# Four network layers over 25,000 edges: the target's factor in the edge weights, the attention's reciprocal later, the layer norm's products on VectorE

**Profile.** The page is one execution under the profiler, slowest core; times in us unless marked ns, Lnnn a source line. Parts: engine busy times, 40 slices in busy tenths (PEclk is TensorE's granted clock), DMA queues, the critical chain, the costliest instruction groups (busy, mean ns, idle before and its releaser), DMA issues.

```text
span 2749.8 us, 22499 instructions
## 1 busy us (share of the span) xinstructions
PE 970.3 (35%) x5713; PEld 684.1 (25%) x5713; DVE 1744.6 (63%) x3728; ACT 459.3 (17%) x931; POOL 1934.2 (70%) x2016
## 2 busy tenths in 40 slices
PE   0360000011158487777633333332132024433331
PEld 0350000011147354444322222221022012221221
DVE  4200000288869387778878888888788858866752
ACT  0120000000026233333211111111221101111100
POOL 6777777777734677777457776776777557777776
PEclk9985555555558788888855555555555556766665
DMA  5980000011102111111022222222122200000000
GB/s 112 208 265 10 2 2 2 9 15 14 15 9 33 55 32 36 36 36 36 23 53 64 60 58 64 57 64 62 33 51 52 42 9 8 7 7 7 8 8 9
DMA packets 191198, 115.06 MB, mean 42 GB/s; under 512 B 143281, under 2 KB 170690, under 8 KB 191105
## 3 DMA queue, kind: packets, MB, share of 16 engines
q1 hardware_dynamic: 128897, 92.70, 12.3%
q0 software_dynamic: 56448, 21.37, 5.6%
q10 hardware_dynamic: 5760, 0.02, 0.1%
HBM read 70.36 MB, written 48.83 MB: 43 GB/s over the span
## 4 chain that ended last, share of the span: by engine, by line
POOL 47%; issue 22%; DVE 18%; POOLq 5%; DVEq 4%; ACT 2%; PE 2%; DMA 1%; SPq 0%; ACTq 0%
POOL Z L442 26%; POOL P L442 7%; POOL aug L468 7%; POOL out L557 7%; DVEq L793 4%; POOLq L507 1%; DVE turned_ L919 1%; DVE banks L1234 1%; DVE banks L1244 1%; DVE msg L941 1%; DVE wide L1263 1%; DVE dsum L1232 1%; DVE dsum L1250 1%; DVE dvar L1238 1%; DVE msg L1330 1%
## 5 line engine op out<-in xcount | busy, mean ns | idle before, releaser
L442 POOL DMA_INDIRECT P<-tab_o,i_safe x392 | 387.1, 987 | 150.1 <-issue 122.7
L442 POOL DMA_INDIRECT Z<-tab_o,i_ptr x196 | 205.6, 1049 | 97.6 <-issue 59.5
L442 POOL DMA_INDIRECT Z<-tab_b,i_ptr x196 | 203.1, 1036 | 66.5 <-issue 62.0
L442 POOL DMA_INDIRECT P<-tab_r,i_safe x196 | 192.1, 980 | 71.5 <-issue 61.1
L557 POOL DMA_INDIRECT out<-P,i_out x196 | 196.8, 1004 | 59.7 <-issue 59.7
L442 POOL DMA_INDIRECT Z<-aug,i_src x196 | 192.6, 982 | 63.1 <-issue 61.1
L442 POOL DMA_INDIRECT Z<-x,i_dst x196 | 186.8, 953 | 68.3 <-issue 61.7
L1421 PE MATMUL banks<-wide 128*32 128x33 f32 x784 | 45.7, 244 | 532.0 <-DVE wide L1046 532.0
L468 POOL DMA_INDIRECT aug<-trow,i_aug x196 | 190.0, 969 | 61.1 <-issue 61.1
L1020 DVE TENSOR_TENSOR sw<-scal,Z 128x14 f32<-128x14 f32 x14 | 2.8, 199 | 340.1 <-DMA Z<-aug,i_src 340.1
L1518 PE MATMUL bank<-idn,dx 128*128 128x128 f32 x200 | 52.5, 427 | 402.3 <-DMA dx<-x 402.3
(11 more groups left out here) (295 smaller groups left out, 3207.0 us busy)
## 6 DMA issues: line engine op xcount, KB each, us to landing
aug<-wide SPq DMA_DIRECT2D x31, 450.0 KB
dx<-x SPq DMA_DIRECT2D x40, 320.0 KB, 3.1
out<-wide SPq DMA_DIRECT2D x40, 320.0 KB, 2.2
wide<-x SPq DMA_DIRECT2D x31, 400.0 KB
wide<-etype SPq DMA_DIRECT2D x13, 896.0 KB, 5.0
tab_o<-P SPq DMA_DIRECT2D x28, 224.0 KB, 2.0
P<-tab_o,i_safe POOLq DMA_INDIRECT x392, 2.4
Z<-x,i_dst POOLq DMA_INDIRECT x196
```

Of the source, the lines that this page charges most:

```text
L442: nc.gpsimd.indirect_dma_start(to(t), None, table, bass.IndirectOffsetOnAxis(ap=index[:, c, t:t + 1], axis=0), bounds_check=limit, oob_is_ ...
```

**Old kernel.**

- median of 3 (lowest to highest): 2746.66 us (2746.39 to 2748.49)
- the profiled execution: time, span: 2751.52 us, 2749.8 us
- GpSimd (POOL) busy: 1934.2 us, 70%
- VectorE (DVE) busy: 1744.6 us, 63%
- TensorE matmul (PE) / ScalarE (ACT) busy: 970.3 us, 35% / 459.3 us, 17%
- chain that ended last: POOL 47%, issue 22%, DVE 18%
- mean granted TensorE clock: 0.633 of full speed

**Task.**

```python
edge_index = jnp.stack([src, dst])
x = _layernorm(x + _L0_gnn_ref(x, src, dst, edge_weight, W, b, gamma, beta))        # GCN, batch norm, relu
x = _layernorm(x + _L1_gnn_ref(x, ..., src, dst, edge_type_86))                     # relations with attention
x = _layernorm(x + _L2_gnn_ref(x, edge_index, edge_weight))                         # three propagations
x = _layernorm(x + _L3_gnn_ref(x, edge_index, edge_weight1, edge_attr_3, edge_attr_5, W))
# L0: norm = dinv[src] * w * dinv[dst];  h = segment_sum((x @ W)[src] * norm, dst) + self loop + b
# L1: a = tanh(relu(<x_hat, y_hat> / sqrt(32)));  nei = segment_sum(a * sum_b c[b] * (h[src] @ basis[b]), dst)
# L2: norm = dis[src] * w * dis[dst]
#     three times: out = clip(0.9 * segment_sum(norm * out[src], dst) + 0.1 * y, 0, 1)
# L3: messages from Clebsch-Gordan products of features and edge attributes, summed per target
```

**Change tried.**

`dinv` and `dis` are multiplied by the edge weight once, for all pairs. The edge's factor then holds both ends' roots, so the product of the run sums with `dinv` (in `a_round`) and with `dis` (in `o_round`) goes away; the last transpose of `a_round` writes `P` itself in place of PSUM. The reciprocal of the attention stage moves behind the run sum's output, the addition and the next pair's dot products, and on GpSimd `scale_r` is written ahead of the next `center_r`. In the layer norm of layer 0 the final product moves from GpSimd to VectorE, with `layer_norm` in place of `center_b`, and GpSimd adds all carried heads in one go before it. One of two buffers of the centred values goes away with it.

```diff
--- before.py
+++ after.py
@@ -168,8 +168,6 @@
         carry = sb("carry", [128, 2])
         y, yc = (sb(n, [128, 2 * PT, D]) for n in ("y", "yc"))
         ysum, yvar, ystd, yr = (sb(n, [128, 2 * PT]) for n in ("ysum", "yvar", "ystd", "yr"))
-        yc_b = (yc, wide[:, 2 * PAIR:2 * PAIR + 2 * PT * D].rearrange("p (t f) -> p t f", f=D))
-        yr_b = (yr, sb("yr2", [128, 2 * PT]))
         sw = sb("sw", [128, PT])
         lost = sb("lost", [128, 2, PT])
         own_sum, own_var, own_std, own_r = (sb(n, [128, PT]) for n in ("own_sum", "own_var", "own_std", "own_r"))
@@ -474,26 +472,14 @@
                 landed("A", c)
                 gather("A", aug[0:N], i_src, c, lambda t: Z[:, c, t, 0:AUG])
 
-            def complete(c):
-
-                if c < PAIRS - 1:
-                    carry_of = gl[:, 0, c].unsqueeze(1).broadcast_to([128, PT, D])
-                    nc.gpsimd.tensor_tensor(msg[:, :, :], over(later[:, c]), carry_of, ALU.mult)
-                    pool.drain()
-                    nc.gpsimd.tensor_tensor(P[:, c], P[:, c], msg[:, :, :], ALU.add).then_inc(pair_added, 1)
-                    pool.drain()
-                elif c < PAIRS:
-                    pool.sem_inc(pair_added, 1)
-
             pool.wait_ge(heads_kept, 1)
-            for c in range(4):
-                complete(c)
-            for c in range(PAIRS):
-                pool.wait_ge(root_b, c + 1)
-                by_side = yr_b[c % RING][:, :].rearrange("p (t h) -> p t h", h=2).unsqueeze(3).broadcast_to([128, PT, 2, D])
-                nc.gpsimd.tensor_tensor(Z[:, c, :, SRC:].rearrange("p t (h f) -> p t h f", f=D), paired(yc_b[c % RING]), by_side,
-                                        ALU.mult).then_inc(stored["B"], 1)
-                complete(c + 4)
+            for c in range(PAIRS - 1):
+                carry_of = gl[:, 0, c].unsqueeze(1).broadcast_to([128, PT, D])
+                nc.gpsimd.tensor_tensor(msg[:, :, :], over(later[:, c]), carry_of, ALU.mult)
+                pool.drain()
+                nc.gpsimd.tensor_tensor(P[:, c], P[:, c], msg[:, :, :], ALU.add).then_inc(pair_added, 1)
+                pool.drain()
+            pool.sem_inc(pair_added, 1)
             for q in range(2):
                 pool.wait_ge(tabled["B"][q], 16 * PAIRS // 2)
             def gather_r(c):
@@ -535,10 +521,12 @@
             for c in range(AHEAD):
                 gather_r(c)
             for c in range(PAIRS - 1):
+                if c:
+                    scale_r(c - 1)
                 center_r(c)
                 if c + AHEAD < PAIRS:
                     gather_r(c + AHEAD)
-                scale_r(c)
+            scale_r(PAIRS - 2)
             for name, prev, table in (("O1", "R", tab_r), ("O2", "O1", tab_o1), ("O3", "O2", tab_o2)):
                 for q in range(2):
                     pool.wait_ge(tabled[prev][q], 16 * PAIRS // 2)
@@ -601,7 +589,7 @@
             act.wait_ge(spread_in, 1)
             nc.scalar.activation(st[:, 4], st[:, 3], ACT.Sqrt, bias=eps[:, 0:1]).then_inc(spread_out, 1)
 
-            def root(name, c, n=2 * PT, yc=yc):
+            def root(name, c, n=2 * PT):
                 for h in range(2):
                     hold(act, centered[name], 2 * c + h + 1)
                     e = slice(h * n // 2, (h + 1) * n // 2)
@@ -640,7 +628,7 @@
                         leave_b(c + 1)
                     if not last(c + 2):
                         fetch_b(c + 2)
-                    root("B", c, 2 * PT, yc_b[j])
+                    root("B", c)
             rounds(act, b_round)
 
 
@@ -895,11 +883,12 @@
             v.tensor_copy(trow[:, :, :, 3], dinv[:, :, :])
             v.tensor_copy(trow[:, :, :, 1], dis[:, :, :]).then_inc(rows_ready, 1)
             settle()
-            v.tensor_scalar(dis[:, :, :], dis[:, :, :], ALPHA, None, ALU.mult)
-            v.tensor_scalar(dinv[:, :, :], dinv[:, :, :], -1.0, None, ALU.mult)
-            settle()
+            v.scalar_tensor_tensor(dis[:, :, :], dis[:, :, :], ALPHA, weight, ALU.mult, ALU.mult)
+            v.scalar_tensor_tensor(endinv[:, :, :], endinv[:, :, :], -1.0, dinv[:, :, :], ALU.mult, ALU.mult)
+            settle()
+            v.scalar_tensor_tensor(dinv[:, :, :], dinv[:, :, :], -1.0, weight, ALU.mult, ALU.mult)
             for c in range(PAIRS - 1):
-                v.scalar_tensor_tensor(later[:, c], home[:, c], PAIR * (c + 1) - 0.5, dinv[:, c], ALU.is_gt, ALU.mult)
+                v.tensor_scalar(later[:, c], home[:, c], PAIR * (c + 1) - 0.5, None, ALU.is_gt)
 
 
             for k in range(6):
@@ -1010,15 +999,15 @@
                     e = slice(h * BLOCK, (h + 1) * BLOCK)
                     v.scalar_tensor_tensor(afm[:, e], two(onward, c)[:, e], back[:, h:h + 1], afm[:, e], ALU.mult, ALU.add)
                 settle()
-                v.transpose(flat(am), afm)
+                v.transpose(flat(P[:, c]), afm)
                 settle()
 
             def a_round(r):
                 for j in range(RING):
                     c = RING * r + j
                     hold(dve, gathered["A"][j], GATHER * (r + 1))
-                    v.tensor_tensor(sw[:, :], col(weight, c), extra(c, 3), ALU.mult)
-                    v.tensor_tensor(col(norm2, c), col(weight, c), extra(c, 1), ALU.mult)
+                    v.tensor_tensor(sw[:, :], col(dinv, c), extra(c, 3), ALU.mult)
+                    v.tensor_tensor(col(norm2, c), col(dis, c), extra(c, 1), ALU.mult)
                     v.tensor_copy(col(i_ptr, c), extra(c, 0))
                     v.tensor_scalar(lost[:, 0], extra(c, 0), float(ROWS * BLOCK - 1), None, ALU.is_gt)
                     v.tensor_tensor(lost[:, 1], trow[:, at(c), :, 0].rearrange("p c t -> p (c t)"), extra(c, 0), ALU.subtract)
@@ -1036,13 +1025,10 @@
                     back_in_blocks(c)
                     back_over_blocks(c)
                     back_out(c)
-                    v.tensor_tensor(msg2[:, :, :], am, over(col(dinv, c)), ALU.mult)
-                    settle()
-                    v.tensor_copy(chunk(P, c), msg2[:, :, :])
                     hold(dve, gram_used, c)
-                    v.tensor_copy(gr[:, 0, :, 1:], msg2[:, :, :])
+                    v.tensor_copy(gr[:, 0, :, 1:], P[:, c])
                     v.tensor_copy(gr[:, 1, :, 1:], chunk(Z, c, DST))
-                    v.tensor_tensor(gl[:, 0], msg2[:, :, :], over(col(ends, c)), ALU.mult)
+                    v.tensor_tensor(gl[:, 0], P[:, c], over(col(ends, c)), ALU.mult)
                     v.tensor_tensor(gl[:, 1], chunk(Z, c, DST), over(col(minus, c)), ALU.mult).then_inc(gram_set, 1)
                     settle()
             for r in range(ROUNDS):
@@ -1102,6 +1088,8 @@
                     op = v.tensor_reduce(yvar[:, e], yq[:, e], AX.X, ALU.add)
                 op.then_inc(var_set[name], 1)
 
+                if name == "B" and not last(c + 1):
+                    normalise(c + 1)
                 hold(dve, std_set[name], c + 1)
                 v.reciprocal(yr[:, 0:n], ystd[:, 0:n])
                 settle()
@@ -1118,33 +1106,14 @@
                                            bank[2 + h][:, 0:PT * D].rearrange("p (t h f) -> p t h f", h=2, f=D), 0.0,
                                            both(c)[:, TILES * h:TILES * (h + 1)], ALU.max, ALU.add).then_inc(bn_used, 1)
 
-            def center_b(c, j):
-
-                w = yc_b[j]
-                v.tensor_reduce(ysum[:, :], y[:, :], AX.X, ALU.add)
-                settle()
-                v.tensor_scalar(ysum[:, :], ysum[:, :], 1.0 / D, None, ALU.mult)
-                settle()
-                if c >= 2:
-                    dve.wait_ge(stored["B"], c - 1)
-                for h in range(2):
-                    e = slice(h * PT, (h + 1) * PT)
-                    v.tensor_tensor(w[:, e], y[:, e], over(ysum[:, e]), ALU.subtract).then_inc(centered["B"], 1)
-                for h in range(2):
-                    e = slice(h * PT, (h + 1) * PT)
-                    dve.wait_ge(squared["B"], 2 * c + h + 1)
-                    op = v.tensor_reduce(yvar[:, e], yq[:, e], AX.X, ALU.add)
-                op.then_inc(var_set["B"], 1)
-                if not last(c + 1):
-                    normalise(c + 1)
-                dve.wait_ge(std_set["B"], c + 1)
-                v.reciprocal(yr_b[j][:, :], ystd[:, :]).then_inc(root_b, 1)
-                settle()
-
+            def b_round(r):
+                for j in range(RING):
+                    c = RING * r + j
+                    layer_norm("B", c, both(c)).then_inc(stored["B"], 1)
+                    settle()
             normalise(0)
             settle()
-            for c in range(PAIRS):
-                center_b(c, c % RING)
+            rounds(dve, b_round)
 
             def basis(name, c, j, n, xb_set, xb_used):
 
@@ -1173,6 +1142,12 @@
                 settle()
                 v.tensor_scalar(att[:, 0], att[:, 2], float(D ** -0.5), 0.0, ALU.mult, ALU.max).then_inc(dot_set, 1)
 
+            def invert(c):
+
```

(15 more changed lines are left out.)

**Predicted.** VectorE or GpSimd was taken to bound each stage, so savings add: 1.0 + 0 + 5.5 + 2.3 + 0.7 + 10.5 = 20 us off 2746.7, giving 2726.5 us, 8 in 10 within 2718 to 2736.

**Outcome.** Change in run time: -0.96%.

The changed kernel takes 2721.72 us (median of 4, 2719.76 to 2723.44) against 2747.57 us before (median of 4): 25.8 us less, ratio 0.9904, 95% interval 0.9887 to 0.9921. Its profiled execution took 2721.50 us, with a span of 2719.7 us.

The account below looks back on a forecast made before the run.

Parts of the forecast that it names:

- Third propagation layer: Layer three: VectorE's own, GpSimd done 20 us earlier; 14 pairs each lose a multiplication and its drain, 10.5 us.
- First and second layer: Propagation layers: layer one loses only VectorE's lag and the last pair's share, 2.3 us; layer two, waiting for gathers, 0.7 us.
- Attention stage: GpSimd bounds most pairs; work moved before the root's wait gains two pairs 6 us together, less 0.7 us: 5.5 us.
- the scaling that starts later: End of the attention stage: the final scaling now starts later and takes 0.7 us off the two pairs' gain.
- Layer norm of layer 0: After the batch norm: less contention in later pairs against VectorE's new product, about 1.2 us, and packed carry additions; zero.
- The route by which the kernel could have become slower: Layer norm: centring and product both slowed, every pair 9 us, costing 26 us, 2753 us; slower by over 0.2%: 0.02.
- Preparation stage: Only the last pair is exposed; it loses a product and a copy: 1.0 us.
- Output stage: The last stage, said to be untouched by the change; no term in the sum.

**Why the prediction was nearly right, term by term.**

The forecast was 2726.5 us, 20 us less than before; measured were 25.8 us less. The main cause is the multiplication that left the propagation layers: with it alone taken out the kernel took 2732.5 us, 14.3 us less than before, and 9.9 us of that came in the third layer, the only one that VectorE bounds.

**Third propagation layer, 10.5 us forecast.** Right: 294.7 to 284.5 us in the changed kernel, 10.2 us or 0.73 us for each of the 14 pairs, the product of 625 ns and its drain. VectorE takes up the last pair 22.4 us after the last gather starts before, and still 14.0 us after, so VectorE's work is the length. Last gather and last pair, timelines of GpSimd and VectorE, before and then after:

```profile
2181.70 0.98 POOL L442 DMA_INDIRECT P<-tab_o,i_safe  x1 [0.30 <-issue]
2204.09 0.62 DVE L1319 TENSOR_TENSOR msg<-P,norm 128x448 f32<-128x448 f32 x1
...
2165.63 1.03 POOL L440 DMA_INDIRECT P<-tab_o,i_safe  x1 [0.30 <-issue]
2179.64 0.62 DVE L1293 TENSOR_TENSOR msg<-P,norm 128x448 f32<-128x448 f32 x1
```

**First and second layer, 2.3 and 0.7 us.** Right in kind, that only VectorE's lag behind the last gather and the last pair's own share come off: they gave 3.3 and 0.3 us (2.4 and 0.8 with the multiplication alone taken out). For layer one the forecast's own figures give more than its 2.3 us: a lag of 1649.6 - 1644.4 - 2.5 = 2.7 us and 0.7 us for the last pair are 3.4 us. In the trace VectorE took up the last pair 5.2 us after the last gather's start before and 2.3 us after, 2.9 us less, while the gathers lasted 0.5 us longer. The same 14 multiplications that brought 10 us in layer three bring 3 here, as the 196 gathers take 252 us whatever VectorE does, and VectorE now waits 9.6 us for them where it waited for none.

**Attention stage, 5.5 us.** The mechanism, that only the last two pairs gain, was right and the term too small: 7.2 us in the changed kernel, 6.7 us with the reciprocal moved alone. Pairs stay 32.4 us apart while GpSimd has gathers to issue, with or without the wait of VectorE. (That figure is no constant: with the fold in the preparation stage alone, and this stage's code as before, five pairs came 31.2 to 31.4 us apart.) At the end the start of pair 12 came 3.4 us sooner against the stage's own start, the distance from pair 12 to pair 13 fell from 31.6 to 29.1 us, and the last pair's stretch to its result from 31.4 to 30.0 us. The forecast gave two pairs 6 us together and took 0.7 us off for the scaling that starts later, which makes 5.3 us and not the 5.5 it went on with. That scaling cost VectorE a wait of 0.90 us. What it missed on the other side is work that was no longer slowed: the first product of the last pair took 1.22 us before and 0.71 us after, and the last pair waited for TensorE 1.7 us before and 0.3 us after, at a granted clock of 0.77 and 0.86. It also missed a loss: tanh's table load of 1.28 us, formerly behind the dot products, is now in front of each pair and costs 1.0 us twice on the path.

**Layer norm of layer 0, counted as zero.** Too low, and so near only by luck: 1.6 us less in the changed kernel, 2.0 us less with this part alone. The forecast set centrings that are no longer slowed (1.16 us in place of 2.74) against VectorE's new product of about 1.2 us a pair and the carry additions in the first pairs, by eye. Two things in that were wrong. It put the slow centrings down to GpSimd's products, the layer norm's own among them. In the trace of before that one (L494) ends as the centring begins at 814.46 us, and what lies beside the centring is GpSimd's multiplication (L481) and addition (L483) of a carry; the last four pairs have the layer norm's product but no carry, and their centrings took 1.16 us. Timeline of GpSimd, before:

```profile
812.65 1.70 POOL L494 TENSOR_TENSOR Z<-yc,yr 128x896 f32<-128x896 f32 x1 [10.67 <-DVE yr L1141]
814.31 0.94 POOL L481 TENSOR_TENSOR msg<-later,wide 128x448 f32<-128x448 f32 x1
815.39 1.34 POOL L483 TENSOR_TENSOR P<-P,msg 128x448 f32<-128x448 f32 x1
```

And it left a term out: `layer_norm` scales the row sums by 1/32 within the centring, where `center_b` had an instruction of its own for it, 0.56 us and a drain in each pair (timeline of VectorE, before):

```profile
813.83 0.56 DVE L1126 TENSOR_SCALAR ysum<-ysum 128x28 f32<-128x28 f32 x1
```

At 0.64 us a pair that is 9 us, an estimate from this trace that no run isolates; without it the stage would by the same estimate have become some 7 us longer and not 1.6 us shorter. Measured from centring to centring, nine pairs beside a carry took 7.2 us each before and the last ones without it 5.6 to 6.0 us; after, the first three take 8.6, 8.3 and 7.7 us while GpSimd adds carries, and the others 6.4 us on the mean. With the additions left out the centrings run 5.1 us faster from first to last and the first comes 6.9 us sooner after the end of the batch norm, so that the additions ahead of and beside the first pairs cost 12.0 us. The route by which the kernel could have become slower, every pair at 9 us (14 times 1.8 us are 25 us, where the forecast has 26), asked GpSimd to work beside all 14 pairs; it has nothing to do after the additions, from 823 to 901 us. Its instructions there are these (timeline of GpSimd, changed kernel):

```profile
821.79 1.33 POOL L480 TENSOR_TENSOR P<-P,msg 128x448 f32<-128x448 f32 x1
901.22 1.05 POOL L440 DMA_INDIRECT Z<-tab_b,i_ptr  x1 [78.10 <-DMA tab_b<-Z]
```

**Preparation stage, 1.0 us.** Too low: 2.9 us in the changed kernel, 2.0 us with the fold there alone. VectorE's work on the last pair fell by 1.0 us as said. The forecast took the gathers, which GpSimd issues, as fixed; they became 2.1 us shorter from first to last start (252.6 to 250.5 us), as its 196 DMA instructions took 8.3 us more than 0.94 us each before and 6.1 us more after. A landing that came 1.2 us later and statistics that came 1.2 us sooner, TensorE's granted clock being 0.69 there in place of 0.50, cancel. The statistics are no effect of the change that is shown: they took 10.3 us in place of 11.5, but 10.2 and 10.6 us in two kernels without the fold as well, and the stretch from the last gather to the release of the batch norm took 28.1 to 29.4 us in kernels without the fold and 28.4 to 29.1 us in the four with it.

**Output stage, unchanged.** Right, though the two profiles differ by 4.5 us there. The same code took 524.0 to 526.3 us in the four kernels with one part of the change, whichever part it was, and 529.0 us in the profile of before. From its first DMA to its last it took 520.6 us before, 516.1 us after and 515.7 to 518.0 us in those four. That speaks for scatter between executions, and would be the main reason why the profiles differ by 30.0 us and the medians by 25.8; a second trace of the kernel before, which would settle it, was not taken.

The parts add up: 14.3 + 5.9 + 0.4 + 3.7 = 24.3 us from four kernels with one part each, against 25.8 us together; the two small ones rest on single executions, and nine executions of the kernel before spread from 2745.4 to 2751.2 us, so that the sum says no more than that no large part is missing.

**What to carry to other kernels.**

Price a removed instruction stage by stage: multiply by the number of pairs only where its engine sets the length, and where another engine does, count the lag between the two and the last pair. When one routine takes the place of another, list every instruction that comes and goes in a pair, the small ones too: here one of 0.56 us, by the estimate above, decided whether a stage became longer or shorter. When work is moved ahead of a wait, look at what the other engine does between the two, as a table load that was hidden may come to stand in front of the next step. Do not take a gather stage as fixed because another engine issues it, and before a difference of a few us is explained by a change, look at how much a stage of unchanged code differs between the same two profiles.

**What the runs showed of the hardware.**

GpSimd's indirect DMA instructions of 0.94 us become longer beside some instructions of VectorE, and VectorE's beside GpSimd's arithmetic. Timeline of the preparation stage before, both engines: a DMA instruction beside three copies keeps 0.95 us, the next, beside two products whose inputs both lie in SBUF, takes 1.26 us.

```profile
706.11 0.95 POOL L442 DMA_INDIRECT Z<-aug,i_src  x1 [0.30 <-issue]
706.22 0.39 DVE L1041 COPY P<-msg 128x448 f32<-128x448 f32 x1
706.53 0.39 DVE L1043 COPY wide<-msg 128x448 f32<-128x448 f32 x1
706.83 0.45 DVE L1044 COPY wide<-Z 128x448 f32<-128x448 f32 x1
707.20 0.61 DVE L1045 TENSOR_TENSOR wide<-msg,scal 128x448 f32<-128x448 f32 x1
707.36 1.26 POOL L442 DMA_INDIRECT Z<-aug,i_src  x1 [0.30 <-issue]
707.72 0.61 DVE L1046 TENSOR_TENSOR wide<-Z,minus 128x448 f32<-128x448 f32 x1
```

In the changed kernel the DMA instruction begins 0.2 us before the same two products, beside the last copy, and takes 1.09 us:

```profile
613.04 0.39 DVE L1030 COPY wide<-Z 128x448 f32<-128x448 f32 x1
613.15 1.09 POOL L440 DMA_INDIRECT Z<-aug,i_src  x1 [0.31 <-issue]
613.34 0.62 DVE L1031 TENSOR_TENSOR wide<-P,scal 128x448 f32<-128x448 f32 x1
613.88 0.62 DVE L1032 TENSOR_TENSOR wide<-Z,minus 128x448 f32<-128x448 f32 x1
```

Of the DMA instructions of 1.02 us or more before, 9 lay beside these two products alone, took 1.25 to 1.37 us and lost 3.0 us together against 0.94 us, three lay beside the last copy and the products and took 1.02 to 1.03 us, and one lay beside the copy that the fold removed; after, 12 lay beside the two products and one or two copies, took 1.02 to 1.12 us and lost 1.5 us, and one beside the products alone took 1.23 us. That speaks for phase, not for the removed copy, as the source of the 2 us, but it is a reading of the trace and was not isolated by a run.

The Trainium skill, "SBUF — State Buffer", "Who interferes with whom", states that a VectorE instruction with two SBUF inputs contends with a GpSimd instruction that reads SBUF. The centring, which has two such inputs, agrees: two of them took 2.79 us beside GpSimd's additions and 1.16 us with the additions left out. The same section reports that copies were seen to stall GpSimd's DMAs and `tensor_tensor` was not, and infers that writing descriptors does not need what the second input takes; the rows above show the reverse, 0.95 us beside the copies and 1.26 us beside the products, and the measurement decides.

TensorE's clock added to a gain, too. With GpSimd's carry additions left out, the first centring of the layer norm of layer 0 came 6.9 us sooner after the end of the batch norm; 4.0 us were the wait itself, and 2.9 us lay behind it, where the granted clock was 0.75 on the mean from 788 to 800 us against 0.50 in the changed kernel, so that the higher level of 2.4 GHz was granted for part of that stretch; the same matmuls came 0.11 us apart there and 0.21 us in the changed kernel.
